# Two reorderings in a two-layer masked-attention kernel: mean products later in the head, last two pairs interleaved by tile

## The diff under test

In the head, the column sums go from the end of step -17 to the end of step -16 on PE, and the products of the mean with Wgk and Wgv from the end of step -15 to the end of step -14; the product with Wgq stays at the end of step -13. On DVE the broadcast x_bar goes from step -16 to step -15, behind the low part of Wev and the bias difference, and the copies of the two products go from step -14 to step -13. At the end, tile j of pair TOTAL-1 comes one tile of pair TOTAL-2 later than before; the number of products and the counts on the semaphores stay as they were.

```diff
             def last_values_products():
-                for j in range(QT):
-                    for g in (TOTAL - 2, TOTAL - 1):
-                        if j == 0:
-                            pe.wait_ge(in_v[g % RING], 16 * (g // RING + 1))
-                            pe.wait_ge(p_lo, g + 1)
-                        tile_product(g, j, 0)
-                        last = tile_product(g, j, 1)
-                    last.then_inc(tile_mm, 1)
+
+                for g, j in ((TOTAL - 2, 0), (TOTAL - 2, 1), (TOTAL - 1, 0), (TOTAL - 2, 2), (TOTAL - 1, 1),
+                             (TOTAL - 2, 3), (TOTAL - 1, 2), (TOTAL - 1, 3)):
+                    if j == 0:
+                        pe.wait_ge(in_v[g % RING], 16 * (g // RING + 1))
+                        pe.wait_ge(p_lo, g + 1)
+                    tile_product(g, j, 0)
+                    last = tile_product(g, j, 1)
+                    if g == TOTAL - 1:
+                        last.then_inc(tile_mm, 1)
@@ PE, head
-                elif t == -17:
+                elif t == -16:
                     pe.wait_ge(setup_dve, 4)
                     pe.wait_ge(setup_act, 5)
                     column_sums()
-                elif t == -15:
+                elif t == -14:
                     global_products()
                 elif t == -13:
                     global_column()
@@ DVE, head
-                elif t == -16:
+                elif t == -15:
+                    dve.wait_ge(wev_hi, 1)
+                    low(w_ev[:, 1, :, 0:D], raw["Wev"][:], w_ev[:, 0, :, 0:D]).then_inc(wev_lo, 1)
+                    nc.vector.tensor_tensor(bev_bc[:], bev_bc[:], blv_bc[:], ALU.subtract).then_inc(mean_set, 1)
                     dve.wait_ge(mean_mm, 1)
                     for h in range(H):
                         ins = nc.vector.tensor_scalar(x_bar[:, h], ones_f[:], acc[:, 0, 2 * h:2 * h + 1], 1.0 / N,
                                                       ALU.mult, ALU.mult)
                     ins.then_inc(mean_set, 1)
-                elif t == -15:
-                    dve.wait_ge(wev_hi, 1)
-                    low(w_ev[:, 1, :, 0:D], raw["Wev"][:], w_ev[:, 0, :, 0:D]).then_inc(wev_lo, 1)
-                    nc.vector.tensor_tensor(bev_bc[:], bev_bc[:], blv_bc[:], ALU.subtract).then_inc(mean_set, 1)
-                elif t == -14:
+                elif t == -13:
                     dve.wait_ge(mean_mm, 2)
                     nc.vector.tensor_copy(gk[:], acc[:, 1, 0:4].rearrange("p (h o) -> p h o", h=H)).then_inc(mean_set, 1)
                     dve.wait_ge(mean_mm, 3)
```

## The program it belongs to

```python
# layer 0: keys and values from x, queries from masked_x
x_bar = mean(x, axis=0)
gK, gV = x_bar @ Wgk, x_bar @ Wgv + bgv          # the "global" key and value
s  = where(adj, (masked_x @ Wlq) @ (x @ Wlk).T / 16, -1e9)
gs = (masked_x @ Wgq) @ gK.T / 16
es, eV = masked_x @ Wes, masked_x @ Wev + bev
m  = max(rowmax(s), gs, es)
le, ge, ee = exp(s - m), exp(gs - m), exp(es - m)
den = sum(le) + ge + ee
x1 = layernorm(x + maximum(le/den @ (x@Wlv + blv) + ge/den*gV + ee/den*eV, masked_x))
# layer 1: plain masked attention on x1
s2 = where(adj.T, (x1 @ Wq.T) @ (x1 @ Wk.T).T, -1e30)
out = layernorm(x1 + softmax(s2) @ (x1 @ Wv.T))
```

## Baseline

| | |
|---|---|
| median of 3 runs | 1644.76 us (1644.62 to 1645.39) |
| the profiled execution's own time | 1644.02 us |
| its span | 1642.2 us |
| PE busy | 1622.2 us (99%) |
| DVE busy | 1211.7 us (74%) |
| share of PE in the chain that ended last | 93% |
| mean granted TensorE clock | 0.998 |
| PE waits up to 130 us: longest | 1.5 us, column sums (L754) for POOL's x_acc (L641) |
| PE waits from 1600 us on: all | 2.1 us, last pairs' products (L810) for a DMA into vring |
| eight key transposes (L683) in the chain at full clock | 0.87 us |

### One profiled run, no edit

The page is one execution under the profiler, slowest core; times in us unless marked ns, Lnnn a source line. Parts: engine busy times, 40 slices in busy tenths (PEclk is TensorE's granted clock), DMA queues, the critical chain, the costliest instruction groups (busy, mean ns, idle before and its releaser), DMA issues.

```text
span 1642.2 us, 25818 instructions
## 1 busy us (share of the span) xinstructions
PE 1622.2 (99%) x10388; PEld 1470.5 (90%) x10388; DVE 1211.7 (74%) x1615; ACT 892.9 (54%) x987; POOL 678.5 (41%) x316
## 2 busy tenths in 40 slices
PE   8999999999999999999999999999999999999998
PEld 7889999998999989988899898989899898989998
DVE  5777787787878778788796766766667676767983
ACT  4435455555655555556555454555555555556564
POOL 4004344444444444435343143434434344444566
PEclk9999999999999999999999999999999999999999
DMA  9445444445445454554445634343343344334344
GB/s 266 129 146 157 135 122 141 138 142 150 143 112 156 133 157 136 160 156 147 137 147 188 219 116 123 116 133 116 113 133 119 126 125 126 121 102 143 121 155 155
DMA packets 179478, 232.30 MB, mean 141 GB/s; under 512 B 75040, under 2 KB 137888, under 8 KB 179360
## 3 DMA queue, kind: packets, MB, share of 16 engines
q1 hardware_dynamic: 179360, 230.66, 46.4%
HBM read 183.37 MB, written 30.47 MB: 130 GB/s over the span
## 4 chain that ended last, share of the span: by engine, by line
PE 93%; DVE 3%; POOL 1%; DMA 1%; SPq 1%; issue 1%; ACT 1%; POOLq 0%; DVEq 0%; ACTq 0%
PE ps_s L658 47%; PE ps_acc L810 15%; PE ps_acc L812 14%; PE ps_acc L811 14%; PE ps_s L683 1%; POOL x_acc L641 1%; DVE run L1151 1%; PE ps_s L793 0%; SPq L453 0%; DMA xslab<-in_x_dram 0%; PE ps_s L799 0%; DVE slots L1135 0%; DMA vring<-v_kept 0%; DVE ebuf L1214 0%; DVE slots L1180 0%
## 5 line engine op out<-in xcount | busy, mean ns | idle before, releaser
L606 POOL TENSOR_TENSOR probs_lo<-slots,probs_hi 128x1024 fp32r<-128x1024 f32 x256 | 631.2, 2467 | 918.7 <-ACT probs_hi L913 918.6
L658 PE MATMUL ps_s<-q_split,keys_hi 128*128 128x512 f32 x2048 | 642.6, 395 | 2.7 <-DVE vring L1077 0.8
L810 PE MATMUL ps_acc<-vring,probs_hi 128*128 128x258 f32 x2048 | 583.3, 285 | 4.7 <-DMA vring<-v_kept 2.1
L812 PE MATMUL ps_acc<-vring,probs_lo 128*128 128x258 f32 x2048 | 580.5, 283 | 0.0
L963 ACT ACTIVATE slots<-slots 128x1024 f32<-128x1024 f32 x256 | 271.5, 1061 | 565.4 <-DVE slots L1180 565.2
L811 PE MATMUL ps_acc<-vring,probs_hi 128*128 128x256 f32 x2048 | 578.5, 282 | 0.0
L1135 DVE TENSOR_TENSOR slots<-ps_s,mask 128x512 f32<-128x512 f32 x512 | 348.7, 688 | 246.6 <-PE ps_s L658 242.6
L658 PEld LDWEIGHTS ps_s<-q_split,keys_hi 128*128 128x128 f32 x2048 | 366.9, 188 | 75.6 <-DVE q_split L1077 7.0
L658 PE MATMUL ps_s<-q_split,keys_lo 128*128 128x512 f32 x1024 | 402.8, 393 | 0.0
L810 PEld LDWEIGHTS ps_acc<-vring,probs_hi 128*128 128x128 f32 x2048 | 386.8, 189 | 15.0 <-issue 3.5
L811 PEld LDWEIGHTS ps_acc<-vring,probs_hi 128*128 128x128 f32 x2048 | 390.6, 191 | 10.4
(11 more groups left out here) (122 smaller groups left out, 720.6 us busy)
## 6 DMA issues: line engine op xcount, KB each, us to landing
vring<-v_kept SPq DMA_DIRECT2D x256, 514.0 KB, 3.5
adj<-in_adj_dram SPq DMA_DIRECT2D x64, 256.0 KB, 3.9
v_kept<-vring SPq DMA_DIRECT2D x27, 514.0 KB, 3.8
rows_max<-in_L_gnn_masked_x_dram SPq DMA_DIRECT2D x16, 512.0 KB, 6.0
xslab<-in_x_dram SPq DMA_DIRECT2D x8, 512.0 KB, 7.7
e_kept<-ebuf SPq DMA_DIRECT2D x8, 512.0 KB, 3.8
ebuf<-e_kept SPq DMA_DIRECT2D x8, 512.0 KB, 5.2
x_rows<-accs SPq DMA_DIRECT2D x8, 512.0 KB, 6.7
```

The costliest lines, as they stand in the source:

```text
L606: nc.gpsimd.tensor_tensor(probs_lo[:, g % SLOTS], pair_slot(g), f32(probs_hi[:, g % RING]), ALU.subtract).then_inc(p_lo, 1)
L658: last = nc.tensor.matmul(dst, lhs(i, h), rhs(j, h), start=n == 0, stop=n == len(terms) - 1)
L810: nc.tensor.matmul(acc[:, j, 0:W], hi, v[:, 0:W], start=first, stop=False, skip_group_check=True)
L812: return nc.tensor.matmul(acc[:, j, 0:W], lo, v[:, 0:W], start=False, stop=final, skip_group_check=True)
```

## Forecast, written ahead of the run

TensorE, busy 99% of the span, was taken to bound the kernel in both places. From 1644.76 us, 2.2 us for the head and 0.5 us for the tail came off: 1642.1 us, range 1640.8 to 1643.9.

## Timing with the edit

The edit hardly moved the run time (-0.16%).

| | before | after |
|---|---|---|
| median of 22 runs each, on the same chips | 1644.47 us (1641.92 to 1648.11) | 1641.24 us (1640.70 to 1644.14) |
| ratio, 95% interval | | 0.9984 [0.9977, 0.9990] |
| the profiled execution's own time | 1644.02 us | 1643.68 us |
| its span | 1642.2 us | 1641.9 us |
| mean granted TensorE clock | 0.998 | 0.998 |

The kernel became faster by 0.16% (2.6 us by the ratio, 3.2 us by the medians). The profiled execution of the changed kernel is 2.4 us longer than its median: its tail was unlucky, as will be seen. A second trace of the same kernel (own time 1641.71 us, span 1639.9 us) stands beside it for the tail.

What follows compares the result with a forecast made beforehand.

Steps and rivals of the forecast that it cites:

- 2.2 us from the head: Head: up to 3.2 us gained from the x_acc wait and half-clock stretch, less 1.0 us of new wait.
- 0.5 us from the tail: Tail: at even odds, the shorter wait leaves TensorE at full clock and the second tile comes earlier; 0.5 us.
- The wait goes: Head: the column sums' 1.54 us wait for x_acc disappears, because one step later x_acc has long been there.
- 1.0 us of new waiting on the PSUM banks: Head: x_bar delays DVE's mask sums by about 1.0 us, so the key transposes' second half waits for a bank.
- The half clock: Head: behind the x_acc wait, 3.4 us at clock 0.51 loses about 1.7 us; the stretch goes with the wait.
- The strongest way to the other side: Head: narrow sums and new wait each lose 1.7 us, bank waits 1.5 us, tail gives nothing; 1646.5 us, no own chance.

## Afterwards

### Why the prediction was right, and which of its steps missed

The forecast was 2.7 us less (1642.1 us): 2.2 us from the head, 0.5 us from the tail. Measured were 2.6 us by the ratio (0.9984 [0.9977, 0.9990]), with medians of 1644.47 us before and 1641.24 us after. The sum came out; two steps under it did not stand as written.

- **Main cause.** TensorE waited 1.5 us in the head for POOL's running sum x_acc, and behind that wait it ran at half clock in two of three traces. Moving the column sums one step later takes both away, and by the mean clocks below the half clock is the larger part of the gain. With the head's reordering alone the kernel was 2.6 us faster by medians (ratio 0.9983 [0.9974, 0.9992]). With nothing moved, but the column sums reading a slab that had long landed, it was 3.9 us faster (0.9976 [0.9967, 0.9986]): so it is the wait for x_acc, and not the place of the narrow sums, that costs.
- **The wait goes, but all or much of it is given back (one term mis-sized, others left out).** The forecast took 1.0 us of new waiting on the PSUM banks, because DVE's x_bar in step -15 would put the mask sums off by 1.0 us. It counted 0.49 us for each of the two x_bar instructions, but 0.49 us is what both take together in the trace of before, and in the changed kernel the mask sums began 0.40 us after x_bar. So 0.3 us is lost there between the halves of the key transposes and 0.25 us behind them, about half of the forecast. A further 0.3 us, not foreseen, is lost at the key transposes of the pair before, which until now had the column sums ahead of them and now follow the scores at once: from their start to the values' products 1.14 us, against 0.83 us where the column sums had kept their place. With the head's reordering alone TensorE also waited 0.40 us for DVE's low part of the keys. From the last scores of step -17 to the Wgq matmuls the moved head takes 23.1, 23.5 and 23.8 us in three traces, and 22.1 us where the column sums read the first slab of x, so that neither wait is there. So 1.1 to 1.8 us is given back, of the 1.8 us (23.85 less 22.07) that the wait cost in a trace without half clock.
- **The half clock is the gain, and it was not a constant (the step that failed).** The forecast read 3.4 us at a clock of 0.51 from one trace and booked its 1.7 us as saved in full. The same wait (1.54, 1.52 and 1.53 us) was followed by 3.4 us, by none and by 6.8 us of half clock in three traces of the unmoved head; the last figure is from a PEclk of 0.74 over 13 us, so 3.4 us lost, twice as many at half clock. Runs of the kernel before, too, differ in it: their mean clocks go from 0.996 (1647.3 us on average) to 0.999 (1642.7 us). Averaged over runs the head's reordering alone raised the granted clock by 0.0015 of the span, 2.4 us, which is nearly the 2.6 us that it gained. That the 2.2 us forecast for the head fits is in part luck: the net wait gave 0 to 0.7 us in the three traces, where 0.5 us was booked, and the clock on average more than the 1.7 us.
- **The tail: the mechanism was right.** The forecast was that tile 0 still ends with the landing of the last transfer, and that only a full clock behind the wait brings the second tile earlier, by about 1.0 us, at even odds. In three traces with the interleaved order the clock stayed up twice, behind waits of 1.34 and 1.48 us; DVE began the second tile 1.47 us behind the first instead of 2.58 us, and the chain from the last load's issue to DVE's last instruction fell from 15.5 to 14.2 and 14.4 us. In the third the transfer took 6.9 us instead of 5.7 us, the wait was 2.39 us, the clock fell to 0.51, and that chain took 17.0 us. With the old order and transposes that nobody reads in the wait, the clock stayed up too and the chain took 14.4 us. From the landing of the load on, the chain takes 8.55 us at full clock with either order, 9.74 us at half clock with the old order and 10.06 us at half clock with the interleaved one: it is the clock, not the order. By time alone the tail's share isn't settled: the interleaved order alone gave a ratio of 0.9994 [0.9985, 1.0003], and the whole change (1642.37 us) ran no more than 0.1 us below the head's reordering alone (1642.45 us) beside it.
- **The strongest way to the other side** was that the narrow column sums and the new bank wait would each drop the clock. In the three traces with the moved head PEclk was 1.00 from 33 to 46 us and from 46 to 60 us, so in these neither did.

The page "TensorE: Matmul & The Clock Gate" of the Trainium skill says, in its Part 1 on the clock gate, that the stretch over which the chip watches TensorE's activity is "free-running", not started by the kernel. The three outcomes of one wait agree with that, but no run here shows where such a stretch began, so this explanation of the spread stays argued, not shown.

What stays open: the 9 runs in which the column sums read the first slab of x had a mean clock of 0.99833, below the 0.99882 of the head's reordering alone; whether the narrow sums in their old place still lower the clock now and then can't be told from one trace. Filling the wait for x_acc with transposes raised the mean clock (0.99736 to 0.99845), but what it did to the time isn't settled (0.3 us less by medians, 1.8 us by the ratio of 0.9989 [0.9980, 0.9998]), and its trace had the clock fallen already before the filling.

### What to carry to other kernels

Where TensorE is the bottleneck, a wait can cost itself plus the half clock that may follow. Here that second part was 0, 1.7 or 3.4 us behind the same wait of 1.5 us, so it differed from execution to execution: read it from the mean granted clock of many runs, not from one trace. Before a small product is moved out of a wait, look at what it stood in front of: here its time had hidden DVE's work on the PSUM banks, and from 1.1 us up to all of the 1.8 us came back. In a tail where another engine's chain sets the pace, ask first when its second piece arrives; a TensorE kept busy through the wait did the same for it as a new order.

### What the runs showed of the hardware that was not expected

The same 1.5 us wait with the same 16 narrow matmuls behind it was followed by 0, 3.4 or 6.8 us at half clock (PEclk 1.00, 0.87 and 0.74 from 33 to 46 us). And the last 514 KB load took 5.6 to 5.9 us from issue to its first use in six traces, but 6.9 and 7.1 us in two, the two that issued it earliest (at 1622.34 and 1621.03 us); why is open. In the first trace of the changed kernel this by itself made the wait of the tail (2.39 us) longer than that of the old one (2.12 us).
